# Moving the softmax steps to the front of VectorE's slot in a two-layer graph kernel

## The diff under test

VectorE's slot begins with the three softmax steps of graph k - 5; the row maximum of the adjacency bank and the rest of v come behind them. The condition on the first of these is worded anew and means the same for the integer bases used here. The other engines' programs stay as they are.

```diff
             def slot(base, k):
-                if base + k > 0:
+                softmax_shift(base, k - ATTN_BEHIND)
+                if not isinstance(base, int) or base + k > 0:
                     adjacency_out(base, k + AMAX_AHEAD)
                 v_rest(base, k - V_BEHIND)
-                softmax_shift(base, k - ATTN_BEHIND)
                 attention_out(base, k - Y_BEHIND)
                 stats_of(base, k + MOMENTS_AHEAD)
                 moments_wait(base, k + MOMENTS_AHEAD)
```

## The program it belongs to

```python
def _L0_gnn_ref(x, W1, W2, b):
    A = jnp.einsum('od,bdn->bon', W1, x)
    C = jnp.einsum('od,bdn->bon', W2, x) + b[None, :, None]
    pre = A[:, :, None, :] + (C - A)[:, :, :, None]
    return jnp.max(jax.nn.relu(pre), axis=-1)

def _L1_gnn_ref(x, adj, Wq, bq, Wk, bk, Wv, bv):
    q = (x @ Wq + bq).reshape(b, n, H, HD)      # k and v likewise
    ...
    scores = jnp.einsum('bihd,bjhd->bhij', q, k) / jnp.sqrt(jnp.float32(HD))
    mask = jnp.where(adj == 0, jnp.float32(-1000000000.0), jnp.float32(0.0))
    weights = jax.nn.softmax(scores + mask[None, None, :, :], axis=-1)
    return jnp.einsum('bhij,bjhd->bihd', weights, v).reshape(b, n, H * HD)

h = jnp.maximum(_layernorm(x), 0.0)
x = x + _L0_gnn_ref(h, adj, adj, L0_gnn_b)
h = jnp.maximum(_layernorm(x), 0.0)
x = x + _L1_gnn_ref(h, adj, Wq, bq, Wk, bk, Wv, bv)
```

## The kernel as it stood

| | us |
|---|---|
| median of three runs (lowest to highest) | 1354.19 (1353.57 to 1355.31) |
| profiled execution: its time, its span | 1353.57, 1351.7 |
| busy: TensorE, GpSimd, VectorE, ScalarE | 1298.4, 1103.6, 1069.5, 943.1 |
| VectorE idle before the rest of v (L439), until ScalarE's head of v | 190.0 |
| one row maximum of the adjacency bank (L434), one rest of v (L439) | 0.67, 0.69 |
| one subtraction (L457): shortest, median, longest | 1.224, 1.643, 2.166 |

### Profiler output for the unedited kernel

The page is one execution under the profiler, slowest core; times in us unless marked ns, Lnnn a source line. Parts: engine busy times, 40 slices in busy tenths (PEclk is TensorE's granted clock), DMA queues, the critical chain, the costliest instruction groups (busy, mean ns, idle before and its releaser), DMA issues.

```text
span 1351.7 us, 30371 instructions
## 1 busy us (share of the span) xinstructions
PE 1298.4 (96%) x11145; PEld 681.7 (50%) x11145; DVE 1069.5 (79%) x2229; ACT 943.1 (70%) x1422; POOL 1103.6 (82%) x1160
## 2 busy tenths in 40 slices
PE   4899999999999999999999999999999999999983
PEld 1345555555555555555555555555555555555542
DVE  6458788788887887878878878878788788788777
ACT  4667777777677677677777776777767777767552
POOL 2678898898888888888888888898888898888652
PEclk9999999999999999999999999999999999999995
DMA  7245566565565565665665656656656566566445
GB/s 204 48 91 123 132 133 135 124 141 134 120 141 132 127 138 128 133 141 120 135 138 126 134 132 133 135 127 137 136 119 141 132 133 132 128 140 126 93 73 132
DMA packets 441491, 173.22 MB, mean 128 GB/s; under 512 B 406784, under 2 KB 406912, under 8 KB 441344
## 3 DMA queue, kind: packets, MB, share of 16 engines
q1 hardware_dynamic: 440000, 171.03, 58.0%
q10 hardware_dynamic: 1344, 0.27, 0.1%
HBM read 37.03 MB, written 33.55 MB: 52 GB/s over the span
## 4 chain that ended last, share of the span: by engine, by line
PE 94%; DVE 2%; ACT 0%; DMA 0%; issue 0%; POOLq 0%; ACTq 0%; DVEq 0%
PE proj L631 49%; PE proj L643 24%; PE sc L660 7%; PE o_ps L675 7%; PE proj L616 6%; DVE y L473 1%; DVE masked L450 0%; DVE row_max L454 0%; DVE shifted L457 0%; DMA probsT<-probs 0%; DVE w L525 0%; POOLq L38 0%; ACT qkT L336 0%; ACT qk L338 0%; DVE out_scale L467 0%
## 5 line engine op out<-in xcount | busy, mean ns | idle before, releaser
L631 PE MATMUL proj<-hT,w 128*128 128x512 f16 x3072 | 688.5, 381 | 9.5 <-DMA hT<-h 5.1
L631 PEld LDWEIGHTS proj<-hT,w 128*128 128x128 f16 x3072 | 291.0, 98 | 358.7 <-issue 14.8
L643 PE MATMUL proj<-w,hT 128*128 128x512 f16 x1536 | 352.4, 379 | 1.1 <-DVE w L525 1.1
L336 ACT ACTIVATE qkT<-proj,bqk_up 128x512 f16<-128x512 f32 x256 | 173.5, 678 | 247.2 <-PE proj L631 247.2
L280 POOL TENSOR_TENSOR qkT<-qk,qkT 128x512 f16<-128x512 f32 x256 | 310.8, 1214 | 29.7 <-ACT qk L338 29.3
L287 POOL TENSOR_TENSOR probs<-probs 128x1024 f16<-128x1024 f32 x128 | 273.1, 2134 | 24.3 <-ACT probs L355 24.3
L263 POOL TENSOR_TENSOR h<-h 128x512 f16<-128x512 f32 x125 | 236.1, 1889 | 11.7 <-ACT h L324 8.3
L643 PEld LDWEIGHTS proj<-w,hT 128*128 128x128 f16 x1536 | 150.2, 98 | 182.5 <-DVE w L525 1.5
L439 DVE SCALAR_TENSOR_TENSOR v<-proj,v 128x512 f16<-128x512 f32 x128 | 88.5, 692 | 190.0 <-ACT v L343 190.0
L473 DVE SCALAR_TENSOR_TENSOR y<-o_ps,out_scale,x 128x64 f32<-128x64 f32 x1024 | 208.3, 277 | 4.6
L457 DVE TENSOR_TENSOR shifted<-masked,row_max 128x1024 f32<-128x1024 f32 x128 | 207.9, 1624 | 4.4
(11 more groups left out here) (59 smaller groups left out, 999.1 us busy)
## 6 DMA issues: line engine op xcount, KB each, us to landing
x_in<-in_x SPq DMA_DIRECT2D x128, 256.0 KB, 3.5
out_x<-y SPq DMA_DIRECT2D x128, 256.0 KB, 2.3
hT<-h SPq DMA_TRANSPOSE x128, 3.0
probsT<-probs SPq DMA_TRANSPOSE x128, 4.3
w_raw<-in_L_gnn_Wq SPq DMA_DIRECT2D x1, 1024.0 KB, 8.9
w_raw<-in_L_gnn_Wv SPq DMA_DIRECT2D x1, 1024.0 KB, 11.1
w_raw<-in_L_gnn_Wk SPq DMA_DIRECT2D x1, 1024.0 KB, 12.8
bv_rows<-in_L_gnn_bv ACTq DMA_DIRECT2D x1, 256.0 KB, 6.6
```

The lines of the kernel that those rows point to most:

```text
L336: nc.scalar.activation(qk_place(k, u, 0), place, ACT.Identity, scale=P_SCALE, bias=bias).then_inc(qk_head_done, 1)
L631: last = nc.tensor.matmul(proj[:, u % 2, :], w16[:, j, s, c, col * P:(col + 1) * P], hT[:, k // GROUP % 2, t, c, :, :].rearrange("p g n -> ...
L643: last = nc.tensor.matmul(proj[:, V_BANK, :], hT[:, k // GROUP % 2, s, c, k % GROUP, :], w16[:, 2, t, c, :], start=(c == 0 and i == 0), st ...
```

## Measured

The kernel now needs 1.5% more time.

The changed kernel took 1374.95 us (median of four runs, 1374.37 to 1375.46) beside 1354.45 us for the kernel before on the same chip: a ratio of 1.0151, 95% interval 1.0134 to 1.0169, so 20.5 us slower. The forecast was 1374 us.

The account below looks back on a forecast made before the run. TensorE was taken to bound the kernel at 10.03 us a graph, so VectorE's reordering gains nothing. Stalls of 0.8 us in one of five of 123 slots add about 20 us, giving 1374 us, between 1354 and 1406.

Parts of the forecast that it names:

- VectorE's gain would not count: On VectorE: reordering pays nothing unless it shortens TensorE's own work, and the change removes none of that work.
- the subtraction waits for a GpSimd operation that is under way: In VectorE's softmax: begun 0.49 us after GpSimd's bias addition, the subtraction took 1.87 us instead of 1.23, read as waiting.
- the moments come later, and that this shifts GpSimd into a near tie: On GpSimd: moments about 1.3 us later put the bias addition 2.54 us into the next slot, the subtraction at 2.57.
- The two factors of the sum: Over 123 slots: a TensorE stall of 0.8 us, and its rate, one slot in five; about 20 us together.
- the time to spare: At the v projection's first weight load (5.44 us): about 0.3 us of slack after the rest of v (near 5.1).
- The rate of one in five: Over 123 slots: one in two to six stalls, giving 16 to 49 us; one in five taken, about 20 us.
- the forecast's own 49 us: Over 123 slots: the upper end of the 16 to 49 us for one stalled slot in two to six.
- the v projection is where TensorE stalls: On TensorE: slack counted to the v projection's first weight load at 5.44 us; hold-up beyond about 0.3 us stalls it.
- the time could stay at 1354 us: Whole kernel: subtraction always first, between two GpSimd operations, and 0.3 us of slack holds; 1354 us; "same" given 0.26.

## Review

### Why the prediction was right, and which terms were off

The main cause of the 20.5 us: in 37 slots (a slot is the time of one graph) GpSimd's bias addition starts just ahead of VectorE's subtraction and holds it up by about 0.96 us; the adjacency maximum, which the change had put behind the subtraction, is then too late for TensorE, and the slot takes 10.53 us instead of 10.03. With the bias addition made to wait for the subtraction, and nothing else undone, the kernel took 1354.51 us, as before the change.

**That VectorE's gain would not count** was right. The change takes away most of VectorE's wait for ScalarE's head of v (190.0 us before, 9.3 us after), and VectorE waits for TensorE's scores instead, 253.8 us. TensorE bounded the kernel, its work is the same, and it got a new wait.

**That the subtraction waits for a GpSimd operation that is under way** was read from one pair of rows, a subtraction of 1.87 us begun 0.49 us after a bias addition, and was right. The hold-up goes both ways: where the subtraction was first by 0.03 us, the bias addition took 2.32 us instead of 1.27. It hangs on the operands: with the row maxima in PSUM all 123 subtractions of the loop took 1.220 to 1.223 us, with the bias addition running beside 115 of them. The Trainium skill states this on its page "SBUF — State Buffer", section "Who interferes with whom": a VectorE instruction with two inputs in SBUF contends with a GpSimd instruction that reads SBUF. By the section "SBUF: two separate sides" of the same page of the Trainium skill, the one that starts first holds the shared port pair to its end. The traces agree, in both directions (a subtraction of 2.19 us behind a bias addition, a bias addition of 2.32 us behind a subtraction) and for the form with one operand in PSUM (1.22 us).

**That the moments come later, and that this shifts GpSimd into a near tie**, was right and was the step that decided. GpSimd's normalisation, which waits for VectorE's moments, was put at 8.05 us behind the masked copy; it came at 7.92 in a slot without hold-up, and later by the hold-up in the others; the bias addition was to be 0.03 us ahead of the subtraction and was 0.16 ahead after a slot without hold-up. GpSimd's work up to the bias addition hangs on that one wait, so a VectorE step that is put ahead of the moments moves all of it.

**The two factors of the sum were both off, and their errors cancelled.** Forecast were stalls of 0.8 us in one slot of five, 19.7 us over 123 slots; measured were 0.50 us in 37, nearly one of three, 18.5 us. The stall was mis-sized in both of its terms: the time to spare was put at 0.3 us and is 0.46 (a hold-up of 0.96 costs 0.50), and the hold-up was put at 1.1, for a lead of 0.03 us where the lead was 0.16. The rate of one in five was picked from a range of two to six, and the phase was taken to recover for several slots. It recovers for two: a stalled slot puts the bias addition 0.31 us behind the start of the next subtraction, the next slot has it 0.03 behind, and the one after that ahead again by 0.15. So the time within 1 us of the forecast is in part luck. The upper end of the range, 1406 us, lies 3 us above what the forecast's own 49 us give. The chances did not fit the forecast: 0.70 stood on slower and 0.26 on the same, and counted at 2% both the 1374 us and the measured time, 1.5% more, are the same.

**That the v projection is where TensorE stalls** was the step that missed. The time to spare was counted at the v projection's first weight load alone, and never at the adjacency product, which comes 0.65 us ahead of the v projection and waits for the evacuation that comes first. All 38 waits that the matmuls show are of the adjacency product; it began 0.50 us late, and the v projection followed it after the usual 0.64 us. With the rest of v alone put behind the softmax steps the kernel took 1355.47 us, ratio 1.0003 (0.9993 to 1.0012), with subtractions of up to 2.37 us: there the rest of v ended up to 5.55 us behind the masked copy at no cost. In the stalled slots of the changed kernel it ends at 5.96, so by an estimate from these two figures it would have held the v projection up by at most about 0.4 us had the adjacency product not already been 0.50 us late. No run shows the two apart at that place.

**That the time could stay at 1354 us**, the strongest way to another end, needed the subtraction to be first always; with both evacuations behind it, that happened only where the bias addition was made to wait.

With the adjacency maximum alone put behind, the kernel took 1397.92 us: VectorE had one step less between the scores and the moments, GpSimd started 0.6 us earlier for the same hold-up, and the bias addition was ahead of the subtraction in 109 slots, not in one of three. The hold-up of 0.83 us less the 0.46 to spare is 0.37 us, and the slot took 10.40 us.

### What to carry to other kernels

An engine off the critical path can still decide the time through what it holds: look for an operation whose longest time is well above its shortest with the same shape (here 1.224 and 2.166 us before the change), find what runs beside the long ones, and ask before a reordering whether that spread will now stand in front of something that the bounding engine waits for. Where two engines loop at the same period, work out the phase between them: moving one step more or less can cost more than moving all. Two ways took the spread away here: the small operand kept in PSUM (subtractions of 1.220 to 1.223 us), and a wait on the engine with time to spare (1.224 to 1.226 us).

### What was not expected of the hardware

The hold-up ends at the boundary between two operations of GpSimd: a subtraction that came during the qk rest was let in ahead of the bias addition that follows it back to back (663.46 us, 0.20 us lost; the bias addition took 2.25 us). What is lost is what is left of the GpSimd operation, less about 0.15 us: 0.34 us were left there and 0.20 lost, and with a lead of 0.16 us 1.11 were left and 0.96 lost. And a lead of hundredths decides: of two starts 0.03 us apart in the trace (673.49 and 673.52) the first kept its 1.23 us and the second took 2.32.
